# A layer's low-rank factors in fp32 on halves of TensorE's array

## The chip, the cores and the metric

The kernel runs on one core of a Trainium2 chip. The time is the device time of one execution in microseconds (us), and a run is given as the median of several. A core has TensorE (PE in the rows, with its weight loads as PEld), VectorE (DVE), ScalarE (ACT), GpSimd (POOL) and SyncE (SP), which run side by side and wait for one another with semaphores. A product (MATMUL) needs its weights loaded into the array first (LDWEIGHTS). PSUM, the memory that products write, has eight banks of 512 fp32 columns.

## What is computed

Two layers on 1024 tokens of 512 values. The second layer's first step is a dense map plus low-rank factors that depend on the batch element: 32 elements of 32 tokens, each picks one of the adapters by its index.

```python
def _L1_cond_ref(x, adapter_mapping, W, b, lora_As, lora_Bs):   # x (32,32,512), R = 16
    base_out = jnp.einsum('bti,oi->bto', x, W) + b
    A = lora_As[adapter_mapping]                                # (32, 512, 16)
    Bm = lora_Bs[adapter_mapping]                               # (32, 16, 512)
    lora_h = jnp.einsum('bti,bir->btr', x, A)
    lora_out = jnp.einsum('btr,bro->bto', lora_h, Bm)
    return base_out + lora_out * 2.0
def _L1_ffn_ref(x, W_gate, W_up, W_down):                       # 512 -> 1792 -> 512
    h = silu(x @ W_gate.T) * (x @ W_up.T)
    return h @ W_down.T
x = x + _L0_ffn_ref(_L0_cond_ref(x, ...), ...)
x = x + _L1_ffn_ref(_L1_cond_ref(x, ...), ...)
```

## The kernel before

Everything is held transposed: features on the 128 partitions (four tiles of 128, `KT`), tokens along the free dimension in two halves of 512 (`NH`, index n). Layer 0's weights are made first, then x1, the input of the second layer, is summed into `x` by VectorE (`x1_sum`, L774) out of banks 0 to 3 for the first half of the tokens and 4 to 7 for the second.

Most products take the place of an fp32 product by three of the type fp32r: ScalarE writes a rounded copy (`_hi`), VectorE the rest (`_lo`), and `three` (L974 to L976) adds hi*hi, hi*lo and lo*hi. Products of plain fp32 data are also possible; the first layer has some (L903, L991).

The low-rank part treats eight batch elements at once: 8 x 16 = 128 adapter columns g against the 256 tokens (`TG`) of those elements. Product A (L1022) makes all 128 x 256 combinations for two groups, 512 columns in bank 3 (or 7) together. VectorE multiplies by a mask (`low_mask`, L790), which keeps for each token only its own element's 16 rows and holds the factor 2, into `ad_m`; ScalarE and VectorE split that into `ad_mhi` and `ad_mlo`. Product B (L1035) then contracts the 128 adapter rows into the 128 outputs of bank m. In the trace the names of the x tiles are shortened to `x_hi`, `x_lo`, and the tiles `w1_hi`, `w1_lo` to `w_hi`, `w_lo`.

The order of each engine is written out by hand, one program per engine. TensorE does for each half n: A (24 products of 256 columns), then for each of the four output tiles m twelve W1 products of 512 columns and six B products of 256. `c_done` rises once per tile m. ScalarE takes each finished bank with its bias into `c_hi` (L435), VectorE the rest into `c_lo` (L800). The gate and up products (L1050, L1051) and the down products (L1083, L1085) follow; they need `c_lo` of the first half at their start, and the first down products need that of the second (they reuse banks 4 to 7). Before x1 comes, ScalarE copies the gathered factors (`ad_hi` L408, `bd_hi` L412) and VectorE makes their rests (`ad_lo` L760, `bd_lo` L766); the raw tiles share their place with `x1_hi`, so `x1_high` (L423) starts behind them. SyncE and GpSimd issue the transfers.

Of the kernel before, what the change touches and what calls it, by code (L numbers as in the profile page):

```python
# [5 lines left out]
F32 = mybir.dt.float32  # L6
F32R = mybir.dt.float32r
# [8 lines left out]
P = 128  # L16
# [22 lines left out]
TG = GB * TB  # L39
M = 1792  # L40
MT = M // P

LAST_SLOT = 2

# [6 lines left out]
C_N = C_BM + TG  # L51
# [11 lines left out]
def build_program(nc, a, out):  # L63
    ctx = ExitStack()
    with ctx:
        def sb(name, shape, dt, stack=ctx):
            return stack.enter_context(nc.sbuf_tensor(name, shape, dt))
# [48 lines left out]
        ad_m = sb("ad_m", [P, 2 * TG], F32)  # L116
        ad_mhi = sb("ad_mhi", [P, 2 * TG], F32R)
        ad_mlo = sb("ad_mlo", [P, 2 * TG], F32R)
# [11 lines left out]
        (w2t_hi, w2t_lo), (bd_hi, bd_lo) = zone(  # L130
            "zone_w2t", 2 * KT * D,
            [("w2t_hi", [P, KT - 1, D], F32R), ("w2t_lo", [P, KT - 1, D], F32R)],
            [("bd_hi", [P, NG, D], F32R), ("bd_lo", [P, NG, D], F32R)])


        (above,), (w01_hi, w01_lo), (ad_hi, ad_lo) = zone(
# [3 lines left out]
            [("ad_hi", [P, KT, D], F32R), ("ad_lo", [P, KT, D], F32R)])  # L140
# [42 lines left out]
                 "w2t_lo_made", "row_made", "x_hi_made", "x_lo_made", "w1_hi_made", "w1_lo_made", "bd_hi_made",  # L183
                 "bd_lo_made", "ad_hi_made", "ad_lo_made", "wc_done", "wc_hi_made", "wc_lo_made", "x1_done",
                 "x1_made", "x1_hi_made", "x1_lo_made", "low_done", "ad_m_made", "ad_mhi_made", "ad_mlo_made",
# [83 lines left out]
        def _(act):  # L269
# [134 lines left out]
            for k in range(KT):  # L404
                if k == 0:
                    act.wait_ge(ad_in, 16 * (B // 2))
                    act.wait_ge(ad_late_in, 16 * (B // 2))
                act.activation(ad_hi[:, k, :].rearrange("p (b r) -> p b r", r=R1), ad_raw[:, :, k * R1:(k + 1) * R1],  # L408
                               ACT.Copy).then_inc(s["ad_hi_made"], 1)
            for g in range(NG):  # L410
                act.wait_ge(bd_in[g], 16)
                act.activation(bd_hi[:, g, :], bd_raw[:, g, :], ACT.Copy).then_inc(s["bd_hi_made"], 1)  # L412
# [4 lines left out]
            act.wait_ge(s["ad_lo_made"], KT)  # L417
            act.wait_ge(s["bd_lo_made"], NG)
# [6 lines left out]

            def low_high(n):
                act.wait_ge(s["ad_m_made"], n + 1)
                if n:
                    act.wait_ge(s["c_done"], KT)
                act.activation(ad_mhi[:, :], ad_m[:, :], ACT.Copy).then_inc(s["ad_mhi_made"], 1)  # L430
# [9 lines left out]
            low_high(0)  # L440
# [4 lines left out]
            low_high(1)  # L445
# [63 lines left out]
        def _(dve):  # L509
# [248 lines left out]
            for k in range(KT):  # L758
                dve.wait_ge(s["ad_hi_made"], k + 1)
                dve.tensor_tensor(ad_lo[:, k, :].rearrange("p (b r) -> p b r", r=R1), ad_raw[:, :, k * R1:(k + 1) * R1],  # L760
                                  ad_hi[:, k, :].bitcast(F32).rearrange("p (b r) -> p b r", r=R1), ALU.subtract
                                  ).then_inc(s["ad_lo_made"], 1)

            for g in range(NG):
                dve.wait_ge(s["bd_hi_made"], g + 1)
                dve.tensor_tensor(bd_lo[:, g, :], bd_raw[:, g, :], bd_hi[:, g, :].bitcast(F32), ALU.subtract  # L766
                                  ).then_inc(s["bd_lo_made"], 1)

# [14 lines left out]
            def low_mask(n):  # L783

                dve.wait_ge(mask_in, 16)
                dve.wait_ge(s["low_done"], n + 1)
                if n:
# [6 lines left out]
                dve.tensor_tensor(ad_mlo[:, :], ad_m[:, :], ad_mhi[:, :].bitcast(F32), ALU.subtract  # L794
                                  ).then_inc(s["ad_mlo_made"], 1)
# [86 lines left out]
        def _(pe):  # L882
# [234 lines left out]
def host_constants(np):  # L1117
    con = np.zeros((P, C_N), np.float32)
    con[:, C_ID:C_ID + P] = np.eye(P)
    rows, toks = np.arange(P)[:, None], np.arange(TG)[None, :]  # L1120
    con[:, C_BM:C_BM + TG] = np.where(rows // R1 == toks // TB, LORA1, 0.0)
# [49 lines left out]
```

## Time and profile before

| | us |
|---|---|
| median of 3 runs | 246.65 |
| lowest, highest | 246.16, 246.80 |
| the profiled execution | 246.08 |
| its span, first to last instruction | 244.4 |
| TensorE busy in the span | 240.1 |
| VectorE busy, ScalarE busy | 112.5, 110.8 |

The span is what the trace covers; about 1.7 us of the profiled execution lie around it. Times in rows are in us from the span's start unless marked ns. A product's own duration contains its way through the array, so products that stream one behind the other overlap in the rows; the distance of their starts is the time that each takes from the stream.

### The profile page before, as it was taken

The page shows a single profiled execution, that of the slowest core. Times are in us where ns is not written, and L with a number is a line of the kernel's source. Part 1 is how long each engine was busy: PE and PEld are TensorE (multiplying, and loading weights), DVE is VectorE, ACT ScalarE, POOL GpSimd, SP SyncE. Part 2 cuts the span into 40 slices and gives each one's busy share as a digit, 9 for nine tenths or more (in the row PEclk, how much of TensorE's full clock was granted, in tenths as well). Part 3 has the DMA queues.
Part 4 walks back from the last instruction along what each step waited for, and adds up shares of the span by engine and source line. Part 5 has one row for each costly group of instructions (what it writes and reads, how often), then busy time and mean ns, then how long its engine had stood idle before and what let it go on. Part 6 is the DMA issues. An engine that isn't in the chain of part 4 may idle for free.

```text
span 244.4 us, 3308 instructions
## 1 busy us (share of the span) xinstructions
PE 240.1 (98%) x1074; PEld 194.1 (79%) x1074; DVE 112.5 (46%) x215; ACT 110.8 (45%) x213; POOL 18.6 (8%) x30
## 2 busy tenths in 40 slices
PE   8999999999999999999999999999999999999994
PEld 3476788888898888888888888888888888888883
DVE  4999899698213224322222433226323333222254
ACT  3787997653225135433443344334443443344230
POOL 1435454000000000000000000000000000000000
PEclk9999999999999999999999999999999999999999
DMA  6997249970000000000000000000300000000004
GB/s 178 279 343 221 57 73 409 392 248 0 0 0 3 0 0 0 3 0 0 0 0 0 0 0 0 0 0 35 138 1 0 0 0 0 0 0 3 0 0 172
DMA packets 10335, 15.60 MB, mean 64 GB/s; under 512 B 3604, under 2 KB 5652, under 8 KB 10324
## 3 DMA queue, kind: packets, MB, share of 16 engines
q1 hardware_dynamic: 9204, 13.77, 17.3%
q0 software_dynamic: 832, 1.57, 1.9%
q10 hardware_dynamic: 288, 0.12, 0.2%
q8 instruction: 5, 0.08, 0.2%
q14 instruction: 6, 0.05, 0.1%
HBM read 13.37 MB, written 2.10 MB: 63 GB/s over the span
## 4 chain that ended last, share of the span: by engine, by line
PE 96%; DVE 2%; issue 1%; DVEq 0%
PE bank L1051 21%; PE bank L1050 21%; PE bank L1083 10%; PE bank L1085 10%; PE bank L975 9%; PE bank L974 9%; PE bank L976 9%; PE bank L935 2%; PE bank L991 1%; PE bank L887 1%; PE bank L943 1%; PE bank L1059 1%; PE bank L1058 1%; PE bank L903 1%; DVE q L600 1%
## 5 line engine op out<-in xcount | busy, mean ns | idle before, releaser
L1051 PE MATMUL bank<-c_lo,gu_w 128*128 128x512 f32 x224 | 87.2, 389 | 0.0
L1050 PE MATMUL bank<-c_hi,gu_w 128*128 128x512 f32 x224 | 87.1, 389 | 0.0
L832 DVE TENSOR_TENSOR h<-gact,bank 128x512 f32<-128x512 f32 x27 | 18.6, 688 | 85.4 <-PE bank L1051 84.4
L1050 PEld LDWEIGHTS bank<-c_hi,gu_w 128*128 128x128 f32 x224 | 42.1, 188 | 8.7
L1051 PEld LDWEIGHTS bank<-c_lo,gu_w 128*128 128x128 f32 x224 | 42.0, 188 | 8.7
L1083 PE MATMUL bank<-h_hi,d_w 128*128 128x512 f32 x104 | 40.5, 389 | 0.0
L1085 PE MATMUL bank<-h_lo,d_w 128*128 128x512 f32 x104 | 40.5, 389 | 0.0
L482 ACT ACTIVATE gact<-bank 128x512 f32<-128x512 f32 x27 | 16.1, 598 | 43.8 <-PE bank L1051 43.8
L488 ACT ACTIVATE h_hi<-h 128x512 fp32r<-128x512 f32 x27 | 17.1, 632 | 40.1 <-DVE h L832 40.1
L836 DVE TENSOR_TENSOR h_lo<-h,h_hi 128x512 fp32r<-128x512 f32 x27 | 18.7, 692 | 9.8 <-ACT h_hi L488 9.8
L1083 PEld LDWEIGHTS bank<-h_hi,d_w 128*128 128x128 f32 x104 | 19.5, 188 | 4.0
L1085 PEld LDWEIGHTS bank<-h_lo,d_w 128*128 128x128 f32 x104 | 19.5, 188 | 4.1
L453 ACT ACTIVATE gu_w<-wg_raw 128x512 fp32r (+1 forms) x28 | 17.4, 622 | 0.0
L459 ACT ACTIVATE gu_w<-wu_raw 128x512 fp32r (+1 forms) x28 | 17.2, 616 | 0.0
L800 DVE SCALAR_TENSOR_TENSOR c_lo<-bank,bias,c_hi 128x512 fp32r<-128x512 f32 x8 | 6.0, 751 | 20.1 <-ACT c_hi L435 20.1
L435 ACT ACTIVATE c_hi<-bank,bias 128x512 fp32r<-128x512 f32 x8 | 5.5, 690 | 18.4 <-PE bank L976 18.4
L974 PE MATMUL bank<-x_hi,w_hi 128*128 128x512 f32 x32 | 12.6, 392 | 0.0
L975 PE MATMUL bank<-x_lo,w_hi 128*128 128x512 f32 x32 | 12.5, 392 | 0.0
L974 PE MATMUL bank<-x_hi,wc_hi 128*128 128x512 f32 x32 | 12.4, 389 | 0.0
L975 PE MATMUL bank<-x_lo,wc_hi 128*128 128x512 f32 x32 | 12.4, 389 | 0.0
L976 PE MATMUL bank<-x_hi,wc_lo 128*128 128x512 f32 x32 | 12.4, 389 | 0.0
L976 PE MATMUL bank<-x_hi,w_lo 128*128 128x512 f32 x32 | 12.4, 389 | 0.0
(148 smaller groups left out, 293.1 us busy)
## 6 DMA issues: line engine op xcount, KB each, us to landing
x<-in_x SPq DMA_DIRECT2D x4, 512.0 KB, 11.4
out_t<-x SPq DMA_DIRECT2D x8, 256.0 KB, 2.1
wg_raw<-in_wg SPq DMA_DIRECT2D x1, 1792.0 KB, 8.6
wu_raw<-in_wu SPq DMA_DIRECT2D x1, 1792.0 KB, 14.0
wd_raw<-in_wd SPq DMA_DIRECT2D x1, 1792.0 KB, 19.9
w<-in_w SPq DMA_DIRECT2D x4, 256.0 KB, 4.0
w_raw<-in_w SPq DMA_DIRECT2D x1, 1024.0 KB, 15.1
q<-in_q SPq DMA_DIRECT2D x1, 512.0 KB, 5.7
```

The lines of the kernel that those rows point to most:

```text
L453: act.activation(gu_w[:, parity, 0, :, :], wg_raw[:, :, bass.ds(col, P)], ACT.Copy).then_inc(s["gu_w_made"], 1)
L459: act.activation(gu_w[:, parity, 1, :, :], wu_raw[:, :, bass.ds(col, P)], ACT.Copy).then_inc(s["gu_w_made"], 1)
L488: act.activation(h_hi[:, parity, :], h[:, parity, :], ACT.Copy).then_inc(s["h_hi_made"], 1)
L832: dve.tensor_tensor(h[:, parity, :], gact[:, parity, :], bank[2 * parity + 1][:, :], ALU.mult).then_inc(s["h_made"], 1)
L836: dve.tensor_tensor(h_lo[:, parity, :], h[:, parity, :], h_hi[:, parity, :].bitcast(F32), ALU.subtract).then_inc(s["h_lo_made"], 1)
L974: pe.matmul(dst, w_hi, v_hi, start=start, stop=False)
L975: pe.matmul(dst, w_hi, v_lo, start=False, stop=False)
L976: return pe.matmul(dst, w_lo, v_hi, start=False, stop=stop)
L1050: pe.matmul(bank[2 * parity + part][:, :], w, c_hi[:, k, tok], start=(k == 0), stop=False)
L1051: mm = pe.matmul(bank[2 * parity + part][:, :], w, c_lo[:, k, tok], start=False, stop=(k == KT - 1))
L1083: pe.matmul(bank[KT + m][:, :], w, h_hi[:, parity, :], start=first, stop=False, skip_group_check=True)
L1085: mm = pe.matmul(bank[KT + m][:, :], w, h_lo[:, parity, :], start=False, stop=last, skip_group_check=True)
```

## The change

A and B of the second layer's low-rank part are now each one fp32 product per piece in place of three fp32r ones, and each call uses half of the array. For A the 128 adapter columns of a group are cut into two halves of 64 (`HR`), each against the 128 tokens (`HT`) of its own four elements: two calls that use the column halves of the array, and write the partition halves of the same 128 columns of the bank. The combinations of one half's adapters with the other half's tokens are no longer made, so the masked tile has 256 columns in place of 512. For B the 64 adapter rows of a half stand in a row half of the array, and each call adds to 128 tokens of bank m; the two row halves that follow each other in the program write to different banks (`HALVES`), and a semaphore `half_added` keeps the second pass over a bank behind the first. B now stands behind the W1 products of all four tiles m, so `c_done` rises four times at the end of each half. The lo copies are gone, and their waits with them.

```diff
+HB = GB // 2
+HR = HB * R1
+HT = HB * TB
+HALVES = ((1, 0), (3, 2), (0, 1), (2, 3))
...
-                act.activation(ad_hi[:, k, :].rearrange("p (b r) -> p b r", r=R1), ad_raw[:, :, k * R1:(k + 1) * R1],
-                               ACT.Copy).then_inc(s["ad_hi_made"], 1)
+                act.activation(ad[:, k, :].rearrange("p (b r) -> p b r", r=R1), ad_raw[:, :, k * R1:(k + 1) * R1],
+                               ACT.Copy).then_inc(s["ad_made"], 1)
...
             act.wait_ge(s["w1_lo_made"], KT)
-            act.wait_ge(s["ad_lo_made"], KT)
-            act.wait_ge(s["bd_lo_made"], NG)
+            act.wait_ge(s["ad_made"], KT)
+            act.wait_ge(s["bd_made"], NG)
...
-                dve.tensor_tensor(ad_lo[:, k, :].rearrange("p (b r) -> p b r", r=R1), ad_raw[:, :, k * R1:(k + 1) * R1],
-                dve.tensor_tensor(bd_lo[:, g, :], bd_raw[:, g, :], bd_hi[:, g, :].bitcast(F32), ALU.subtract
...
-                if n:
-                    dve.wait_ge(s["ad_mlo_made"], 1)
-                mask = con[:, C_BM:C_BM + TG].unsqueeze(1).to_broadcast([P, 2, TG])
+                mask = con[:, C_BM:C_BM + HT].unsqueeze(1).to_broadcast([P, 2, HT])
                 dve.tensor_tensor(ad_m[:, :].rearrange("p (g t) -> p g t", g=2),
-                                  bank[KT * n + 3][:, :].rearrange("p (g t) -> p g t", g=2), mask, ALU.mult
+                                  bank[KT * n + 3][:, 0:2 * HT].rearrange("p (g t) -> p g t", g=2), mask, ALU.mult
                                   ).then_inc(s["ad_m_made"], 1)
-                dve.wait_ge(s["ad_mhi_made"], n + 1)
-                dve.tensor_tensor(ad_mlo[:, :], ad_m[:, :], ad_mhi[:, :].bitcast(F32), ALU.subtract
...
             for n in range(NH):
-                pe.wait_ge(s["x1_lo_made"], (n + 1) * KT)
-
+                pe.wait_ge(s["x1_made"], (n + 1) * KT)
+                pe.wait_ge(s["ad_made"], KT)
                 for gg in range(2):
                     g = 2 * n + gg
                     for k in range(KT):
-                        mm = three(bank[KT * n + 3][:, gg * TG:(gg + 1) * TG], ad_hi[:, k, g * P:(g + 1) * P],
-                                   ad_lo[:, k, g * P:(g + 1) * P], x1_hi[:, k, g * TG:(g + 1) * TG],
-                                   x1_lo[:, k, g * TG:(g + 1) * TG], k == 0, k == KT - 1)
+                        for h in range(2):
+                            rows, tok = slice(h * HR, (h + 1) * HR), n * N + gg * TG + h * HT
+                            mm = pe.matmul(bank[KT * n + 3][rows, gg * HT:(gg + 1) * HT],
+                                           ad[:, k, g * P + h * HR:g * P + (h + 1) * HR], x[:, k, tok:tok + HT],
+                                           start=(k == 0), stop=(k == KT - 1))
                 mm.then_inc(s["low_done"], 1)
+                pe.wait_ge(s["x1_lo_made"], (n + 1) * KT)
                 for m in range(KT):
...
-                    pe.wait_ge(s["ad_mlo_made"], n + 1)
-                    for gg in range(2):
-                        g = 2 * n + gg
-                        mm = three(bank[KT * n + m][:, gg * TG:(gg + 1) * TG], bd_hi[:, g, m * P:(m + 1) * P],
-                                   bd_lo[:, g, m * P:(m + 1) * P], ad_mhi[:, gg * TG:(gg + 1) * TG],
-                                   ad_mlo[:, gg * TG:(gg + 1) * TG], False, gg == 1)
-                    mm.then_inc(s["c_done"], 1)
+                pe.wait_ge(s["bd_made"], NG)
+                for i, places in enumerate(HALVES):
+                    if i >= 2:
+                        pe.wait_ge(s["half_added"], 4 * n + 2 * (i - 1))
                     for gg in range(2):
                         g = 2 * n + gg
+                        for h in range(2):
+                            m, rows, tok = places[h], slice(h * HR, (h + 1) * HR), gg * TG + h * HT
+                            mm = pe.matmul(bank[KT * n + m][:, tok:tok + HT], bd[rows, g, m * P:(m + 1) * P],
+                                           ad_m[rows, gg * HT:(gg + 1) * HT], start=False, stop=(i >= 2 and gg == 1))
+                            if gg == 1:
+                                mm.then_inc(s["c_done" if i >= 2 else "half_added"], 1)
```

What stands on TensorE around the first half's low-rank part, before: A goes straight from the x1 products of bank 7 into bank 3, and the first B block follows the W1 products of bank 0 (12 there, the last shown) and precedes those of bank 1.

```order
L976 MATMUL bank7<-x_hi,wc_lo 128x512
L974 MATMUL bank3<-x1_hi,ad_hi 128x256 [waits x1_lo_made]
L975 MATMUL bank3<-x1_lo,ad_hi 128x256
L976 MATMUL bank3<-x1_hi,ad_lo 128x256
...
L976 MATMUL bank0<-x1_hi,w1_lo 128x512
L974 MATMUL bank0<-ad_mhi,bd_hi 128x256 [waits ad_mlo_made]
L975 MATMUL bank0<-ad_mlo,bd_hi 128x256
L976 MATMUL bank0<-ad_mhi,bd_lo 128x256
```

The same place in the changed kernel (its lines have other numbers: `three` is L954 to L956, A is L1004, B is L1025). A row with fp32 operands stands for one call.

```order
L1004 MATMUL bank3<-x,ad 64x128 [waits ad_made,x1_made]
L1004 MATMUL bank3<-x,ad 64x128 x15
L954 MATMUL bank0<-x1_hi,w1_hi 128x512 [waits x1_lo_made]
...
L956 MATMUL bank3<-x1_hi,w1_lo 128x512
L1025 MATMUL bank1<-ad_m,bd 128x128 [waits bd_made]
L1025 MATMUL bank0<-ad_m,bd 128x128
...
L1025 MATMUL bank3<-ad_m,bd 128x128
L1025 MATMUL bank2<-ad_m,bd 128x128
...
L1025 MATMUL bank0<-ad_m,bd 128x128 [waits half_added]
L1025 MATMUL bank1<-ad_m,bd 128x128
```

A is sixteen calls of 128 columns in place of 24 products of 256, and all sixteen calls of B have moved behind the 48 W1 products, in pairs over two banks; the wait for `ad_m_made` before bank 3's W1 products stays where it was.

On ScalarE, between x1 and the gate weights, before:

```order
L423 ACTIVATE x1_hi<-x 128x512 [waits x1_made] x7
L430 ACTIVATE ad_mhi<-ad_m 128x512 [waits ad_m_made]
L435 ACTIVATE c_hi<-bank0,bias1 128x512 [waits c_done,bias_in]
...
L435 ACTIVATE c_hi<-bank3,bias1 128x512 [waits c_done]
L430 ACTIVATE ad_mhi<-ad_m 128x512 [waits c_done,ad_m_made]
L453 ACTIVATE gu_w<-wg_raw 128x512 [waits gate_up_in]
```

and after:

```order
L427 ACTIVATE x1_hi<-x 128x512 [waits x1_made] x7
L433 ACTIVATE c_hi<-bank0,bias1 128x512 [waits c_done,bias_in]
...
L433 ACTIVATE c_hi<-bank3,bias1 128x512 [waits c_done]
L449 ACTIVATE gu_w<-wg_raw 128x512 [waits gate_up_in]
```

The two `ad_mhi` copies are gone; the order of the rest is the same, and each `c_hi` still waits for a `c_done`, which TensorE now gives later.

## Rows read from the trace of the kernel before

**Rows 1.** The page: busy us and share of each engine; the chain by engine.

```profile
PE 240.1 (98%) x1074; PEld 194.1 (79%) x1074; DVE 112.5 (46%) x215; ACT 110.8 (45%) x213; POOL 18.6 (8%) x30
...
PE 96%; DVE 2%; issue 1%; DVEq 0%
```

**Rows 2.** Waits of TensorE, whole run: who was waited for, total, times, longest.

```profile
PE bank L887 <- PEq L1164: 0.9, 1, 0.9
PE bank L922 <- ACT diag_fixed L296: 0.2, 1, 0.2
```

**Rows 3.** Stretches: length, busy us (instructions) of each engine, granted clock, DMA.

```profile
55.27:58.14 2.87, 2.87 (x25) 2.87 (x24) 2.77 (x6) 1.33 (x3) 0.00 (x0) 1.00 0.00 0
58.14:60.89 2.75, 2.75 (x15) 2.21 (x13) 1.86 (x3) 0.63 (x1) 0.00 (x0) 1.00 0.00 0
...
55.27:88.70 33.43, 33.43 (x193) 29.45 (x192) 11.27 (x17) 9.47 (x16) 0.00 (x0) 1.00 0.00 0
```

**Rows 4.** Groups of instructions by line and shape: busy us, mean ns of one.

```profile
L974 PE MATMUL bank<-x_hi,ad_hi 128*128 128x256 f32 x16 | 4.5, 283 | 0.0
```

**Rows 5.** Timeline, TensorE and its loads, start of A: start, length in us.

```profile
55.27 0.28 PE L974 MATMUL bank<-x_hi,ad_hi 128*128 128x256 f32 x1
55.27 0.19 PEld L975 LDWEIGHTS bank<-x_lo,ad_hi 128*128 128x128 f32 x1
```

**Rows 6.** Timeline of TensorE's products: B, A of the second half, gate, down.

```profile
60.89 0.28 PE L974 MATMUL bank<-ad_mhi,bd_hi 128*128 128x256 f32 x1
...
61.48 0.28 PE L976 MATMUL bank<-ad_mhi,bd_lo 128*128 128x256 f32 x1
61.60 0.40 PE L974 MATMUL bank<-x_hi,w_hi 128*128 128x512 f32 x1
...
71.98 0.28 PE L974 MATMUL bank<-x_hi,ad_hi 128*128 128x256 f32 x1
...
74.86 0.40 PE L974 MATMUL bank<-x_hi,w_hi 128*128 128x512 f32 x1
...
88.70 0.40 PE L1050 MATMUL bank<-c_hi,gu_w 128*128 128x512 f32 x1
...
95.98 0.39 PE L1083 MATMUL bank<-h_hi,d_w 128*128 128x512 f32 x1
```

**Rows 7.** The chain, 21 to 26 us: start, length, the fp32 products of L991.

```profile
22.02 3.43 PE bank L991 x8
```

**Rows 8.** All products of L903 (fp32, full array): ns min/median/max.

```profile
L903 PE MATMUL bank<-lora x8: 592/592/697, 5.8 to 9.4; 128*128 128x512 f32 x8
```

**Rows 9.** Timeline 6.6 to 8.6 us, products and loads; L911 uses 32 rows.

```profile
6.65 1.02 PE L903 MATMUL bank<-lora 128*128 128x512 f32 x2
7.60 0.43 PE L911 MATMUL bank<-place,ones 32*128 32x64 f32 x2
7.96 0.70 PE L903 MATMUL bank<-lora 128*128 128x512 f32 x1
7.60 0.29 PEld L911 LDWEIGHTS bank<-place,ones 32*128 32x128 f32 x2 [0.76 <-issue]
7.96 0.30 PEld L903 LDWEIGHTS bank<-lora 128*128 128x128 f32 x2
```

**Rows 10.** Timeline of ScalarE and VectorE at the evacuations and the first h.

```profile
61.86 0.69 ACT L435 ACTIVATE c_hi<-bank,bias 128x512 fp32r<-128x512 f32 x1 [1.89 <-PE bank L976]
...
88.90 0.69 ACT L435 ACTIVATE c_hi<-bank,bias 128x512 fp32r<-128x512 f32 x1 [2.77 <-PE bank L976]
90.80 0.60 ACT L482 ACTIVATE gact<-bank 128x512 f32<-128x512 f32 x1 [1.21 <-PE bank L1051]
...
89.63 0.75 DVE L800 SCALAR_TENSOR_TENSOR c_lo<-bank,bias,c_hi 128x512 fp32r<-128x512 f32 x1 [2.71 <-ACT c_hi L435]
92.65 0.69 DVE L832 TENSOR_TENSOR h<-gact,bank 128x512 f32<-128x512 f32 x1 [2.27 <-PE bank L1051]
...
94.04 0.69 DVE L836 TENSOR_TENSOR h_lo<-h,h_hi 128x512 fp32r<-128x512 f32 x1 [0.36 <-ACT h_hi L488]
```

More of the change, by code:

```diff
@@ L50 @@
 C_BM = C_OWN + CODES
-C_N = C_BM + TG
+C_N = C_BM + HT
 FIXED = 5
@@ L115, in build_program @@
         w1_lo = sb("w1_lo", [P, KT, D], F32R)
-        ad_m = sb("ad_m", [P, 2 * TG], F32)
-        ad_mhi = sb("ad_mhi", [P, 2 * TG], F32R)
-        ad_mlo = sb("ad_mlo", [P, 2 * TG], F32R)
+        ad_m = sb("ad_m", [P, 2 * HT], F32)
         def zone(name, size, *uses):
@@ L127, in zone @@
             return got
-        (w2t_hi, w2t_lo), (bd_hi, bd_lo) = zone(
+        (w2t_hi, w2t_lo), (bd,) = zone(
             "zone_w2t", 2 * KT * D,
             [("w2t_hi", [P, KT - 1, D], F32R), ("w2t_lo", [P, KT - 1, D], F32R)],
-            [("bd_hi", [P, NG, D], F32R), ("bd_lo", [P, NG, D], F32R)])
-        (above,), (w01_hi, w01_lo), (ad_hi, ad_lo) = zone(
+            [("bd", [P, NG, D], F32)])
+        (above,), (w01_hi, w01_lo), (ad,) = zone(
             "zone_above", 2 * KT * D,
@@ L139, in build_program @@
             [("w01_hi", [P, KT, D], F32R), ("w01_lo", [P, KT, D], F32R)],
-            [("ad_hi", [P, KT, D], F32R), ("ad_lo", [P, KT, D], F32R)])
+            [("ad", [P, KT, D], F32)])
         (w0, q, w2t, dsb), (w01,), (wc_hi, wc_lo, wd_raw), (gu_w, d_w) = zone(
@@ L182, in build_program @@
                  "levels", "w2t_made", "coded_made", "quant", "w01_hi_made", "w01_lo_made", "w2t_hi_made",
-                 "w2t_lo_made", "row_made", "x_hi_made", "x_lo_made", "w1_hi_made", "w1_lo_made", "bd_hi_made",
-                 "bd_lo_made", "ad_hi_made", "ad_lo_made", "wc_done", "wc_hi_made", "wc_lo_made", "x1_done",
-                 "x1_made", "x1_hi_made", "x1_lo_made", "low_done", "ad_m_made", "ad_mhi_made", "ad_mlo_made",
+                 "w2t_lo_made", "row_made", "x_hi_made", "x_lo_made", "w1_hi_made", "w1_lo_made", "bd_made",
+                 "ad_made", "wc_done", "wc_hi_made", "wc_lo_made", "x1_done",
+                 "x1_made", "x1_hi_made", "x1_lo_made", "low_done", "ad_m_made", "half_added",
                  "c_done", "c_hi_made", "c_lo_made", "gu_w_made", "d_w_made", "gate_done", "up_done",
@@ L407, in _ @@
                     act.wait_ge(ad_late_in, 16 * (B // 2))
-                act.activation(ad_hi[:, k, :].rearrange("p (b r) -> p b r", r=R1), ad_raw[:, :, k * R1:(k + 1) * R1],
-                               ACT.Copy).then_inc(s["ad_hi_made"], 1)
+                act.activation(ad[:, k, :].rearrange("p (b r) -> p b r", r=R1), ad_raw[:, :, k * R1:(k + 1) * R1],
+                               ACT.Copy).then_inc(s["ad_made"], 1)
             for g in range(NG):
                 act.wait_ge(bd_in[g], 16)
-                act.activation(bd_hi[:, g, :], bd_raw[:, g, :], ACT.Copy).then_inc(s["bd_hi_made"], 1)
+                act.activation(bd[:, g, :], bd_raw[:, g, :], ACT.Copy).then_inc(s["bd_made"], 1)
             act.activation(spare[:, 1:2], ones[:, 0:1], ACT.Silu)
             act.wait_ge(s["w1_lo_made"], KT)
-            act.wait_ge(s["ad_lo_made"], KT)
-            act.wait_ge(s["bd_lo_made"], NG)
+            act.wait_ge(s["ad_made"], KT)
+            act.wait_ge(s["bd_made"], NG)
             def x1_high(i):
@@ L424, in x1_high @@
                                ).then_inc(s["x1_hi_made"], 1)
-            def low_high(n):
-                act.wait_ge(s["ad_m_made"], n + 1)
-                if n:
-                    act.wait_ge(s["c_done"], KT)
-                act.activation(ad_mhi[:, :], ad_m[:, :], ACT.Copy).then_inc(s["ad_mhi_made"], 1)
             def c_high(i):
@@ L439, in _ @@
                 x1_high(i)
-            low_high(0)
             act.wait_ge(bias_in, 32)
@@ L444, in _ @@
                 c_high(m)
-            low_high(1)
             act.wait_ge(gate_up_in, 32)
@@ L756, in _ @@
                                   ).then_inc(s["w1_lo_made"], 1)
-            for k in range(KT):
-                dve.wait_ge(s["ad_hi_made"], k + 1)
-                dve.tensor_tensor(ad_lo[:, k, :].rearrange("p (b r) -> p b r", r=R1), ad_raw[:, :, k * R1:(k + 1) * R1],
[L761 to L765, printed above, removed]
-                dve.tensor_tensor(bd_lo[:, g, :], bd_raw[:, g, :], bd_hi[:, g, :].bitcast(F32), ALU.subtract
-                                  ).then_inc(s["bd_lo_made"], 1)
             def x1_sum(i):
@@ L786, in low_mask @@
                 dve.wait_ge(s["low_done"], n + 1)
-                if n:
-                    dve.wait_ge(s["ad_mlo_made"], 1)
-                mask = con[:, C_BM:C_BM + TG].unsqueeze(1).to_broadcast([P, 2, TG])
+                mask = con[:, C_BM:C_BM + HT].unsqueeze(1).to_broadcast([P, 2, HT])
                 dve.tensor_tensor(ad_m[:, :].rearrange("p (g t) -> p g t", g=2),
-                                  bank[KT * n + 3][:, :].rearrange("p (g t) -> p g t", g=2), mask, ALU.mult
+                                  bank[KT * n + 3][:, 0:2 * HT].rearrange("p (g t) -> p g t", g=2), mask, ALU.mult
                                   ).then_inc(s["ad_m_made"], 1)
-                dve.wait_ge(s["ad_mhi_made"], n + 1)
-                dve.tensor_tensor(ad_mlo[:, :], ad_m[:, :], ad_mhi[:, :].bitcast(F32), ALU.subtract
-                                  ).then_inc(s["ad_mlo_made"], 1)
             def c_low(i):
@@ L1119, in host_constants @@
     con[:, C_ID:C_ID + P] = np.eye(P)
-    rows, toks = np.arange(P)[:, None], np.arange(TG)[None, :]
-    con[:, C_BM:C_BM + TG] = np.where(rows // R1 == toks // TB, LORA1, 0.0)
+    rows, toks = np.arange(P)[:, None] % HR, np.arange(HT)[None, :]
+    con[:, C_BM:C_BM + HT] = np.where(rows // R1 == toks // TB, LORA1, 0.0)
     tri = np.tril(np.ones((CODES, CODES - 1)))
```

## The prediction

> **What bounds the kernel now.** I read the page's busy shares and chain first: TensorE (PE) is busy 98% of the 244.4 us span and carries 96% of the chain that ended last [rows 1]. Then PE's waits: in the whole run it waits 0.9 us and 0.2 us, both in the first eleven microseconds [rows 2]. So after that nothing can get shorter except PE's own stream, and whatever is taken off VectorE (DVE) or ScalarE (ACT) gains nothing by itself. The granted clock is 1.00 over the stretch that changes, its upper level of 2.4 GHz [rows 3]. What counts is the distance from one PE start to the next, not the "mean ns of one", which contains the way through the array: a 256-column product lasts 283 ns in the groups [rows 4] but 24 of them take 2.87 us, 0.12 us apart [rows 3].
>
> **What goes.** The low product A of the first token half runs from 55.27 to 58.14, 2.87 us for 24 products; that of the second half from 71.98 to 74.86, 2.88 us. Between two blocks of W1 products stands one B block of six: 60.89 to 61.60, 0.71 us, and there are eight. Sum 2.87 + 2.88 + 8 x 0.71 = **11.43 us**, all on the chain [rows 1, 6]. That is 96 products at 0.119 us.
>
> **What comes.** 64 calls in fp32. An fp32 call is two instructions: the four fp32 calls of L991 are eight rows and take 3.43 us, 0.429 us for 512 columns [rows 7]. A 128-column instruction is a quarter, 0.107 us of streaming. A and B are 32 calls each, so 64 instructions each, 128 in all.
>
> What no row shows is two products in the two halves of the array at once. The bounds come from the nearest rows. At the low end both halves stream together, always: 128 x 0.107 / 2 = 6.85 us. With no overlap and loads hidden: 128 x 0.107 = 13.7 us. At the high end each instruction costs what the two of L911 do (two products over 32 rows of the array, 64 columns, where the weight load isn't hidden): a union of 0.43 us less the last one's 0.27 is 0.16 us between starts, 128 x 0.16 = 20.5 us [rows 9]. I take the overlap, because the calls alternate between halves and share neither array half nor, in B, bank; and for the price of a slot in which two instructions run side by side I take the 0.119 us of the f32r products, the nearest row with a load under a stream of 0.107 us: 64 slots x 0.119 = **7.65 us**. In program order the two instructions of one call come together, so the second of half 0 runs beside the first of half 1, and the second of half 1 beside the first of the next call: still two to a slot.
>
> The array is also divided anew: full to columns, columns to full, full to rows, rows to columns, again to full and to rows, and back to full before the gate products, seven times. The trace has a division into rows at L911. The L903 product ahead of it starts at 7.08 (two in 1.02 us from 6.65, the last 0.592 long) and streams 0.43, to 7.51; L911's load starts at 7.60 and its stream 0.11 later, 7.71: 0.20 us lost. On the way back L911's second product ends at 8.03, less the 0.166 us way through the array (592 - 426 ns) 7.86; the next L903 product is 697 ns long where others are 592, it streams from 7.96 + 0.105 = 8.07: again 0.20 us [rows 8, 9]. For loads of half the columns I take 0.05 off, twice: 7 x 0.20 - 0.10 = **1.3 us**. Ends: 0 (a column division could be free) and 1.8 (0.25 each).
>
> The Trainium skill, page "TensorEngine Tiling (Array Packing)", section Key Properties, says that changing the tiling mode drains the array and that different tiles load and multiply in parallel. The bubbles of 0.20 us agree with the first; no row here shows the second. Without the first the sum would be 1.3 us better, without the second the last rival below holds.
>
> **Sum:** -11.43 + 7.65 + 1.3 = **-2.5 us**. The profiled execution took 246.08 us (span 244.4), the median of the three shown is 246.65; I take the difference off the median: **244.2 us**.
>
> **Edits at nothing, and what covers them.** DVE loses four ad_lo, four bd_lo and two ad_mlo, ACT two ad_mhi; no PE wait hung on them [rows 2]. The fp32 copies of ad and bd cost ACT what the f32r ones did. A's start now asks for x1_made, which DVE reaches before x1_lo_made. Behind the wait for ad_m before the fourth bank lie three blocks of 2.75 us [rows 3].
> The eight evacuations move: c_done now rises only at the end of each token half, so four c_hi (0.69) and four c_lo (0.75) stand in a bunch. For the first half, low_mask(1) is queued on DVE behind the c_lo: some 3.6 us after the end of B, while PE asks for it only after A and three blocks, 2 + 8.2 us. For the second half the bunch falls under the first gate and up products: these start at 88.70 and the first down product at 95.98, 7.3 us later [rows 6, 10]. The last c_lo would be done 4 x 0.69 + 0.75 = 3.5 us in; behind it wait SiLU (before at 90.80, 2.1 us in; now some 2.8) and h (before at 92.65, 3.95 us in, when the up product is done). h keeps its time, h_lo ended at 94.73, 1.2 us ahead of the down product. Nothing is late; if that cover were gone, 1 us.
> The half_added waits ask for the calls before last: one group of eight instructions lies between, 0.48 us, against 0.166 us through the array and about 0.1 to the semaphore's reader (a product that ends at 61.76 has its c_hi at 61.86) [rows 6, 10]. Hidden; if each of the four stalled it would be 0.1 us each.
>
> **Rivals.**
> 1. **The weight loads bound B, and it ends slower.** Place: L1025. L911's two loads fill 0.29 us, the last of them 0.18: 0.11 us from one to the next, for 32 rows; the full-array L903 loads at 7.96 fill 0.30 with 0.19 for the last, the same 0.11 [rows 8, 9]. So a load over 64 rows and 128 columns should be 0.11 too. Before it lay under one stream of 0.107 to 0.119; now two streams share that time, and if loads go one after the other there are 64 x 0.11 = 7.0 us for B. A's loads have half the columns, 0.055: with one load ahead of the running product, a call pair of A takes 107 + 53 + 107 + 53 ns, 0.080 an instruction, 5.1 us. Sum 7.0 + 5.1 + 1.3 - 11.43 = +2.0, **248.7 us**; with A at its full overlap (3.8) +0.7, 247.4 us. It decides from the point where an instruction of B costs over 0.10 us. For it: where loads lie under products, each starts when the product before it starts, and not earlier [rows 5]. Against: in a full array it could not. The Trainium skill, "TensorE: Matmul & The Clock Gate", section "LDWEIGHTS (loading the stationary operand)", has a load's time go by columns and not by rows; the 0.11 at 32 and at 128 rows agree.
> 2. **The halves don't run at once**: fp32 instructions go through one by one. 128 x 0.107 + 1.3 - 11.43 = +3.6, **250.3 us**; with the loads not hidden (0.16) +10.4, 257.0 us. For it: no row shows an overlap. Against: the program gives each call its own half.
> 3. **Only A gains, or only B**, the other streaming singly: 3.8 + 6.9 + 1.3 - 11.43 = +0.6, 247.2 us.
>
> **How the numbers follow.** Forecast 0.40 (its own range 243.1, with 6.85 us and 1.0 for the divisions, to 245.4), rival 1 0.33, rival 2 0.17, rival 3 0.10. A measurement of this kernel can tell about 0.3%, 0.7 us, from no change. Rivals 1 and 3 at their cheap ends fall within it: 0.13. Slower by more: 0.45, faster 0.42, the last being the forecast and a little of rival 1 without the cost of the divisions. The range reaches from the forecast's low end to beyond rival 1 and leaves out rival 2: 243.2 to 249.3.
>
> **What would show it.** Starts of L1004 and L1025 0.055 to 0.06 us apart, A of about 2.0 us and B of 2.0 us a half; each of the seven divisions with 0.2 us without a stream; 48 W1 products in a row at 0.227. Rival 1: L1025 at 0.107 to 0.11 while L1004 is below 0.085. Rival 2: both at 0.107 or more. Wrong in another way: a PE wait at L1025 for half_added, at the fourth bank for ad_m, or at the first down product for c_lo.

## The result and the profile after

| | before | after |
|---|---|---|
| median, us | 246.73 (246.16 to 247.02, 4 runs) | 242.89 (242.63 to 243.27, 4 runs) |
| the profiled execution, its span | 246.08, 244.4 | 243.27, 241.6 |

The ratio of the times is 0.9853, 95% interval 0.9836 to 0.9870: the changed kernel is 1.5% faster, some 3.6 us (the two medians differ by 3.84), where 2.5 us were forecast and the low end of the stated range was 243.2. All executions here had a mean granted clock of 0.998 to 1.000 but two, one of ten in the experiment on A (0.853, 269.83 us), which its ratio leaves out, and the probe of loads (0.971).

The page of the changed kernel, busy us and chain by engine, answers to [rows 1]; under it TensorE's waits of the whole run, which answer to [rows 2].

```profile
PE 237.3 (98%) x1106; PEld 189.7 (79%) x1106; DVE 104.9 (43%) x205; ACT 108.8 (45%) x211; POOL 19.6 (8%) x30
...
PE 96%; DVE 2%; issue 1%; DVEq 0%
```
```profile
PE bank L867 <- PEq L1154: 0.9, 1, 0.9
PE bank L902 <- ACT diag_fixed L300: 0.2, 1, 0.2
```

Nothing has changed in what bounds the kernel: TensorE's own stream. It waits where it waited before, so the difference must lie in how long its products take. The stretches of the changed kernel between the first A product and the first gate product (length, busy us and count of each engine, granted clock, DMA), beside [rows 3]:

```profile
55.72:57.81 2.09, 2.09 (x34) 1.83 (x33) 2.09 (x4) 0.87 (x2) 0.00 (x0) 1.00 0.00 0
57.81:68.72 10.91, 10.91 (x48) 8.82 (x48) 1.36 (x3) 0.40 (x1) 0.00 (x0) 1.00 0.00 0
68.72:72.80 4.08, 4.08 (x66) 3.70 (x66) 1.57 (x3) 2.29 (x4) 0.00 (x0) 1.00 0.01 4
72.80:83.71 10.91, 10.91 (x48) 8.82 (x48) 1.48 (x3) 2.21 (x5) 0.00 (x0) 1.00 0.00 0
83.71:85.89 2.18, 2.18 (x34) 1.97 (x33) 0.00 (x0) 0.45 (x1) 0.00 (x0) 1.00 0.00 0
55.72:85.89 30.17, 30.17 (x226) 25.15 (x225) 6.50 (x11) 6.22 (x11) 0.00 (x0) 1.00 0.00 1
```

They are A, the W1 products, B with the next A, W1, B. The whole is 30.17 us where it was 33.43 [rows 3]: **3.26 us less**. A and B with all that the divisions of the array cost are 2.09 + 4.08 + 2.18 = 8.35 us in place of 11.43. The W1 products are 10.91 us a half; before, the half from 58.14 to 71.27 held them and three B blocks:

```profile
58.14:71.27 13.13, 13.13 (x69) 11.12 (x67) 4.11 (x6) 2.70 (x4) 0.00 (x0) 1.00 0.00 0
```

13.13 - 3 x 0.71 = 11.0 us, so each half also saves 0.1 us.

TensorE's timeline of the changed kernel (start and length in us; a row with a count is a run of products) at these places, answers to [rows 6]:

```profile
55.49 0.39 PE L956 MATMUL bank<-x_hi,wc_lo 128*128 128x512 f32 x1
55.81 1.97 PE L1004 MATMUL bank<-x,ad 128*64 128x128 f32 x32
57.70 0.50 PE L954 MATMUL bank<-x_hi,w_hi 128*128 128x512 f32 x1
58.04 0.40 PE L955 MATMUL bank<-x_lo,w_hi 128*128 128x512 f32 x1
...
68.49 0.39 PE L956 MATMUL bank<-x_hi,w_lo 128*128 128x512 f32 x1
68.81 2.06 PE L1025 MATMUL bank<-ad_m,bd 64*128 64x128 f32 x32
70.79 1.97 PE L1004 MATMUL bank<-x,ad 128*64 128x128 f32 x32
72.69 0.50 PE L954 MATMUL bank<-x_hi,w_hi 128*128 128x512 f32 x1
```

and the durations of all products and loads of A, in ns (min/median/max):

```profile
L1004 PEld LDWEIGHTS bank<-x,ad x64: 132/137/137, 55.8 to 72.4; 128*64 128x64 f32 x64
L1004 PE MATMUL bank<-x,ad x64: 272/273/323, 55.8 to 72.5; 128*64 128x128 f32 x64
```

How these are read: 32 instructions in 1.97 us, the last 0.27 long, are 1.70 us for 31 starts, **0.055 us an instruction**, while one alone streams 0.107. Two are always under way: they start as a pair, 0.007 us apart, and I call the time from one pair to the next a slot. Rows from the middle of A and of B, away from the longer first instructions, give its size:

```profile
56.18 1.48 PE L1004 MATMUL bank<-x,ad 128*64 128x128 f32 x24
69.13 1.62 PE L1025 MATMUL bank<-ad_m,bd 64*128 64x128 f32 x26
```

12 pairs of A: (1.48 - 0.27 - 0.01) / 11 = 0.109 us a slot. 13 pairs of B: (1.62 - 0.27 - 0.01) / 12 = 0.112 us. A division of the array shows as a hole: the last x1 product starts at 55.49 and would be followed at 55.72; A's first starts at 55.81 and its 323 ns say that it streams 0.05 later, 55.86. Back to the full array, the first W1 product is 0.50 us long where others have 0.39 to 0.40, so it streams from 57.81, while A's last one ends its stream at 57.61.

The bunch of evacuations that the change makes at the end of the second half, on ScalarE and VectorE, answers to [rows 10]; below it TensorE at the first down product:

```profile
85.44 2.42 ACT L433 ACTIVATE c_hi<-bank,bias 128x512 fp32r<-128x512 f32 x4 [10.43 <-PE bank L1025]
87.99 0.60 ACT L478 ACTIVATE gact<-bank 128x512 f32<-128x512 f32 x1
...
86.16 2.73 DVE L780 SCALAR_TENSOR_TENSOR c_lo<-bank,bias,c_hi 128x512 fp32r<-128x512 f32 x4 [11.88 <-ACT c_hi L433]
89.85 0.69 DVE L812 TENSOR_TENSOR h<-gact,bank 128x512 f32<-128x512 f32 x1 [0.96 <-PE bank L1041]
...
91.23 0.69 DVE L816 TENSOR_TENSOR h_lo<-h,h_hi 128x512 fp32r<-128x512 f32 x1 [0.36 <-ACT h_hi L484]
```
```profile
93.17 0.39 PE L1073 MATMUL bank<-h_hi,d_w 128*128 128x512 f32 x1
```

The gate products stream from 85.89. c_lo ends at 88.89, 3.0 us in; h starts 3.96 us in, as before; h_lo ends at 91.92, 1.25 us ahead of the down product. The cover held.

### The profile page after: what moved, and what is told of

It reads as the page before. It is cut to its first block, busy times and chain, and to the rows that moved or that the text cites. A ratio compares the mean times of both kernels' runs of the same rounds, so it can differ in the third digit from the quotient of the medians.

```text
span 241.6 us, 3361 instructions
## 1 busy us (share of the span) xinstructions
PE 237.3 (98%) x1106; PEld 189.7 (79%) x1106; DVE 104.9 (43%) x205; ACT 108.8 (45%) x211; POOL 19.6 (8%) x30
## 4 chain that ended last, share of the span: by engine, by line
PE 96%; DVE 2%; issue 1%; DVEq 0%
PE bank L1040 21%; PE bank L1041 21%; PE bank L1075 10%; PE bank L1073 10%; PE bank L954 7%; PE bank L956 7%; PE bank L955 7%; PE bank L915 2%; PE bank L1025 2%; PE bank L1004 2%; PE bank L971 1%; PE bank L867 1%; PE bank L883 1%; PE bank L923 1%; PE bank L1049 1%
## 5 line engine op out<-in xcount | busy, mean ns | idle before, releaser
L780 DVE SCALAR_TENSOR_TENSOR c_lo<-bank,bias,c_hi 128x512 fp32r<-128x512 f32 x8 | 5.5, 746 | 23.8 <-ACT c_hi L433 23.8
L433 ACT ACTIVATE c_hi<-bank,bias 128x512 fp32r<-128x512 f32 x8 | 4.8, 688 | 22.7 <-PE bank L1025 22.7
L954 PE MATMUL bank<-x_hi,w_hi 128*128 128x512 f32 x32 | 12.7, 396 | 0.0
L956 PE MATMUL bank<-x_hi,w_lo 128*128 128x512 f32 x32 | 12.5, 389 | 0.0
L954 PE MATMUL bank<-x_hi,wc_hi 128*128 128x512 f32 x32 | 12.4, 389 | 0.0
L956 PE MATMUL bank<-x_hi,wc_lo 128*128 128x512 f32 x32 | 12.4, 389 | 0.0
```

What stands on the lines that cost most here:

```text
L954: pe.matmul(dst, w_hi, v_hi, start=start, stop=False)
L956: return pe.matmul(dst, w_lo, v_hi, start=False, stop=stop)
```

## The experiments

The theory after the result: two halves of the array load and stream at once, every slot of 0.109 us (A) or 0.112 us (B) holds two instructions; seven divisions of the array take back 1.3 us. Rivals: the gain comes from fp32 in place of three products and from the crossed combinations that are no longer made; weight loads go one after the other and would set a floor; the divisions cost nothing. Each experiment is the changed kernel with one edit, but for the first, which repeats it, and the last, which has two. A table at the end of this section sets them side by side.

**The changed kernel again.**

> The changed kernel unaltered, timed again beside the kernel before. In the trace TensorE's stretch from the first A product to the first gate product became 3.26 us shorter (33.43 to 30.17). If that is the whole gain, the difference of the medians is 3.3 us, ratio 0.987. If something outside the stretch also became faster, as the earlier ratio of 0.9853 would have it, 3.6 us or more.

Measured: 243.37 us, ratio 0.9860, interval 0.9824 to 0.9896. Together with the first measurement's 0.9853 it can't tell 0.987 (3.3 us) from 3.6 us; both intervals hold 0.987. So the stretch of 3.26 us is enough to explain the gain, and that something else became faster isn't shown. The two profiled executions differ by 2.8 us of span because in the later one the first-layer products ran later, by 0.4 us already 8 us after the start: the last x1 product starts at 55.49 there and at 55.04 before. In this third one it starts at 55.58, and in the experiments below, in which TensorE's program up to there is the same, at 54.81 to 56.00. This part, which the change leaves alone, moves by 1.2 us from one execution to another.

**A, one column half at a time.**

```diff
-                for gg in range(2):
-                    g = 2 * n + gg
-                    for k in range(KT):
-                        for h in range(2):
+                for h in range(2):
+                    for gg in range(2):
+                        g = 2 * n + gg
+                        for k in range(KT):
```

> Product A with the same 32 calls, but all calls of one column half before those of the other; nothing else. Theory (two halves stream at once): the overlap goes, 64 instructions at 0.107 us in place of 0.0545, +3.3 us against the changed kernel, about 246.2 us, starts of L1004 0.107 us apart. Rival (the gain is that fp32 needs fewer passes and that the crossed combinations are left out, not the overlap): no change, 242.9 us.

**B, one row half at a time.**

```diff
-                for i, places in enumerate(HALVES):
-                    if i >= 2:
-                        pe.wait_ge(s["half_added"], 4 * n + 2 * (i - 1))
+                for h in range(2):
+                    for m in range(KT):
+                        if h:
+                            pe.wait_ge(s["half_added"], 4 * n + m + 1)
...
```

> Product B with the same 32 calls, but for each token half all four banks on one row half, then all four on the other. Theory: overlap gone, 64 instructions at 0.107 us in place of 0.0545, +3.3 us, about 246.2 us. Rival (B would be as fast in any order): 242.9 us. A spacing above 0.107 would say that weight loads of a row half are not hidden under its own stream.

Measured: 245.65 us (ratio to before 0.9959, interval 0.9939 to 0.9978) and 245.63 us (0.9969, interval 0.9952 to 0.9987). TensorE's timeline, A of the first and B of the second:

```profile
55.13 3.33 PE L1004 MATMUL bank<-x,ad 128*64 128x128 f32 x32
```
```profile
68.22 3.50 PE L1025 MATMUL bank<-ad_m,bd 64*128 64x128 f32 x32
```

The same 32 instructions take 3.33 us in place of 1.97 and 3.50 in place of 2.06: 1.36 and 1.44 us a token half, 2.7 and 2.9 us in all. The overlap is real and each half of the change lives on it; with either taken away about 1 us of the gain is left. Added up, an estimate, the two lose 5.6 us, more than the 3.3 gained. These kernels keep fp32 and leave the crossed combinations out as before, so the rival that these are the gain falls too. Rows from the middle of the first piece of each:

```profile
55.51 1.15 PE L1004 MATMUL bank<-x,ad 128*64 128x128 f32 x9
68.43 1.28 PE L1025 MATMUL bank<-ad_m,bd 64*128 64x128 f32 x10
```

One half alone costs (1.15 - 0.27) / 8 = 0.110 us an instruction of A (0.109 in the steps between single starts) and (1.28 - 0.27) / 9 = 0.112 of B. By the expectation's own sign, B's spacing above 0.107 says that a row half's load is not wholly hidden under its stream.

Both losses came out below the 3.3 us expected. 31 starts at 0.107 would be 3.3 us from first to last, and there are 3.06. TensorE's loads of A in three windows of 0.5 us each (a row has all that touch the window) show where the rest is:

```profile
55.51 0.68 PEld L1004 LDWEIGHTS bank<-x,ad 128*64 128x64 f32 x6
```
```profile
56.49 0.74 PEld L1004 LDWEIGHTS bank<-x,ad 128*64 128x64 f32 x10
```
```profile
57.53 0.68 PEld L1004 LDWEIGHTS bank<-x,ad 128*64 128x64 f32 x6
```

At 56.5, where the program goes from one half to the other, there are ten where there are six elsewhere: products of the second half start while some of the first half's are still to come. The starts of the products agree: a second sequence with the same steps of 0.109 begins at 56.49, with a product 324 ns long as the first of A is, while three more of the first sequence follow up to 56.82. The rows don't name the half; that the second sequence is the other half is read from this. So instructions a few ahead of their turn are taken up if their half is free, and the one change of half still overlaps.

**fp32 without halves.** A and B as fp32 products of the full array over 256 tokens, with the full mask.

```diff
-                        for h in range(2):
-                            rows, tok = slice(h * HR, (h + 1) * HR), n * N + gg * TG + h * HT
-                            mm = pe.matmul(bank[KT * n + 3][rows, gg * HT:(gg + 1) * HT],
...
+                        mm = pe.matmul(bank[KT * n + 3][:, gg * TG:(gg + 1) * TG], ad[:, k, g * P:(g + 1) * P],
+                                       x[:, k, g * TG:(g + 1) * TG], start=(k == 0), stop=(k == KT - 1))
```

> fp32 in place of three fp32r products for A and B, but on the full array with 256 tokens per call, no halves and no divisions of the array; B stays behind all W1 products. Theory: 64 instructions of 0.214 us, 13.7 us in place of the 8.36 of the changed kernel: +5.3 us, 248.2 us, so 1.5 to 2.0 us slower than before. Rival (fp32 and the missing copies are the gain): below 246.7 us.

Measured: 248.32 us, ratio 1.0064, interval 1.0040 to 1.0087: 5 us above the changed kernel and 1.6 above the one before. A takes

```profile
55.36 3.61 PE L1002 MATMUL bank<-x,ad 128*128 128x256 f32 x16
```

that is (3.61 - 0.39) / 15 = 0.215 an instruction (twice the 0.107 of 128 columns, and little more), 3.4 us for A where the three fp32r products took 2.87. fp32 with the copies on DVE and ACT gone is a loss without the halves; the rival falls.

**Four more divisions.** A's second group stands behind the first W1 block.

```diff
+                low_group(0)
                 pe.wait_ge(s["x1_lo_made"], (n + 1) * KT)
                 for m in range(KT):
+                    if m == 1:
+                        low_group(1).then_inc(s["low_done"], 1)
                     if m == KT - 1:
                         pe.wait_ge(s["ad_m_made"], n + 1)
```

> The changed kernel with A's second group of 256 tokens behind the first W1 block, so that the array is divided and undivided once more per token half, four changes more in all; every product the same. Theory (each change costs 0.15 us into column halves and 0.20 us back to the full array): 2 x 0.35 = +0.7 us, 243.7 us. Rival (a change drains nothing that counts, the gaps in the trace are there for another reason): 243.0 us.

Measured: 243.41 us beside 246.23 of before in the same session, ratio 0.9895, interval 0.9874 to 0.9917, against 0.9853 and 0.9860 of the changed kernel: some 0.9 us more, which contains the moving start; TensorE's stretch around the low-rank part is 0.75 us longer. The trace prices it: the last product before the second group, the group, the first after it.

```profile
58.83 0.39 PE L956 MATMUL bank<-x_hi,w_lo 128*128 128x512 f32 x1
59.15 1.09 PE L1004 MATMUL bank<-x,ad 128*64 128x128 f32 x16
60.17 0.50 PE L954 MATMUL bank<-x_hi,w_hi 128*128 128x512 f32 x1
```

From 59.06 (58.83 + 0.227) to 60.28 (60.17 + 0.105) is 1.22 us for 16 instructions whose 8 slots are 0.87: 0.35 us for a pair of divisions. The drains are a cost, as expected.

**What a load costs alone.** Eight sequences behind the last product, with 32 moving columns so that the load decides. Their results go nowhere; the time of the run (258.04 us) says nothing.

```diff
...
+            for i in range(8):
+                pe.matmul(bank[0][:, 0:32], bd[0:HR, 0, 0:P], ad_m[0:HR, 0:32], start=True, stop=True)
+            for i in range(8):
+                for h in range(2):
+                    probe_row(i, h)
...
```

> The changed kernel, and behind the last down product eight sequences of fp32 products with 32 moving columns, so short that the weight load decides: full array; one row half; the row halves in turn; one column half; the column halves in turn; then one row half with 128 columns; then fp32r products with full loads and 256 and 128 columns. Their results are not used and the run's time says nothing. Theory (a load goes by its columns and those of the two halves run at once): 0.107 us an instruction in the full array and in one row half, 0.055 with the row halves in turn; 0.055 in one column half, 0.027 with the column halves in turn. Rival (loads go one after the other whichever half they are for): 0.107 with the row halves in turn, 0.055 with the column halves in turn. The fp32r products: 0.119 us at 256 columns; at 128 the same if the load sets it, 0.066 if the stream does.

TensorE's timeline, one window from the middle of each sequence, away from the changes between them: L1107 full array, L1120 one row half, L1110 the row halves in turn, L1125 one column half, L1114 the column halves in turn (the x29), L1130 a row half with 128 columns, L1132 and L1134 fp32r with 256 and 128. Under it the stretches with the granted clock (the column behind POOL's).

```profile
238.09 1.39 PE L1107 MATMUL bank<-ad_m,bd 128*128 128x32 f32 x11
239.88 1.39 PE L1120 MATMUL bank<-ad_m,bd 64*128 64x32 f32 x11
...
242.24 2.53 PE L1110 MATMUL bank<-ad_m,bd 64*128 64x32 f32 x21
245.36 1.25 PE L1125 MATMUL bank<-ad_m,bd 128*64 128x32 f32 x10
...
246.78 1.79 PE L1114 MATMUL bank<-ad_m,bd 128*64 128x32 f32 x29
249.27 2.98 PE L1130 MATMUL bank<-ad_m,bd 64*128 64x128 f32 x13
252.77 1.48 PE L1132 MATMUL bank<-w_lo,w_hi 128*128 128x256 f32 x6
254.58 1.48 PE L1134 MATMUL bank<-w_lo,w_hi 128*128 128x128 f32 x6
```
```profile
238.00:240.00 2.00, 2.00 (x21) 1.96 (x19) 0.69 (x1) 0.00 (x0) 0.00 (x0) 1.00 0.94 349
240.00:242.00 2.00, 2.00 (x21) 2.00 (x21) 0.00 (x0) 0.00 (x0) 0.00 (x0) 0.82 0.17 59
242.00:244.00 2.00, 2.00 (x23) 2.00 (x22) 0.00 (x0) 0.00 (x0) 0.00 (x0) 0.50 0.00 0
```

The time from start to start is (length less the last one's own) / (count - 1). At clock 1.00 the full array costs (1.39 - 0.28) / 10 = 0.111 us and one row half (1.39 - 0.27) / 10 = 0.112. From 242 on the clock is at its lower level, 0.50 or 1.2 GHz, and the other six are to be compared with one another. The row halves in turn cost (2.53 - 0.40) / 20 = 0.107 an instruction, so 0.213 from one to the next in the same half. One column half costs (1.25 - 0.29) / 9 = 0.107, the two in turn (1.79 - 0.29) / 28 = 0.054. So a load goes by its columns, at this level 0.213 us for 128 and 0.107 for 64, and **the loads of two halves run at once**, by rows and by columns alike: one after the other they would cost twice what the sequences in turn show. The rival of serial loads falls. The row halves in turn ran only at the lower level here; at full clock B of the changed kernel shows the same, two loads of 128 columns in a slot of 0.112.

Two more readings. At full clock an instruction in one row half costs 0.112 with 32 columns, and 0.112 with 128 in B's serial version: with a quarter of the stream nothing is gained. So in B the load sets the slot, and its 0.112 is the price of a load of 128 columns; in A, with loads of half the columns, the slot is 0.109. And L1130 costs (2.98 - 0.42) / 12 = 0.213, the fp32r products (1.48 - 0.415) / 5 = 0.213 with 256 columns and with 128: with half the columns nothing falls, so at 128 columns their stream no longer sets the time, and 0.213 is what a load of 128 columns costs at this level. The 0.013 us by which an fp32r product of 256 columns lies above its stream at full clock doesn't show here; where it comes from stays open.

**A in column quarters.** If two pieces run at once, four may; no run so far shows it.

```diff
-                        for h in range(2):
-                            rows, tok = slice(h * HR, (h + 1) * HR), n * N + gg * TG + h * HT
+                        for h in range(4):
+                            rows, tok = slice(h * QR, (h + 1) * QR), n * N + gg * TG + h * QT
...
```

> A in column quarters: 32 adapter columns (two batch elements) against their 64 tokens in each of four calls, in place of two calls of 64 by 128; the mask product spreads its 128 columns over the 256 that B reads. Theory (quarters run at once too): a slot falls from 0.109 to about 0.055 us at the same number of slots, 32 x 0.055 = -1.7 us, 241.3 us. Rival (so many short instructions meet a floor of issue, 256 products and loads in 3.5 us): no gain, 243.0 us.

Measured: 241.51 us beside 246.23, ratio 0.9810, interval 0.9783 to 0.9836. A, twice as many instructions, takes

```profile
55.30 1.10 PE L1008 MATMUL bank<-x,ad 128*32 128x64 f32 x64
```

(1.10 - 0.22) / 63 = 0.014 an instruction: 0.87 us less a token half than with halves, as the theory has it.

**One section.** A of both halves, then B of both, behind the first W1 block. B opens the banks and W1 adds to them.

```diff
+                    if (n, m) == (0, 1):
+                        low(0)
+                        low(1)
+                        high(0)
+                        high(1)
...
```

> A of both token halves, then B of both, in one section behind the first W1 block; B opens the banks and W1 adds to them. Three changes of the array's division in place of seven, and c_done rises per bank again. Theory: 8.36 us become 7.0 + 0.5, -0.8 us, 242.2 us. Rival (a new wait: A of the second half asks for x1_made of all eight, which came 2.0 us behind the end of the x1 products, or B for the mask product): 243.0 us or more, with a wait of TensorE in the trace.

Measured: 242.31 us beside 246.23, ratio 0.9831, interval 0.9808 to 0.9854, no new wait of TensorE. The section:

```profile
58.72 0.39 PE L1040 MATMUL bank<-x_hi,w_lo 128*128 128x512 f32 x1
59.04 3.71 PE L1003 MATMUL bank<-x,ad 128*64 128x128 f32 x64
62.69 3.84 PE L1017 MATMUL bank<-ad_m,bd 64*128 64x128 f32 x64
66.46 0.50 PE L1036 MATMUL bank<-x_hi,w_hi 128*128 128x512 f32 x1
```

From 58.95 to 66.57 are 7.62 us for what takes 8.35 in the changed kernel: 0.73 us for four divisions fewer.

**Both together.** The two edits above in one kernel.

> A in column quarters and A and B of both token halves in one section, together. The quarters alone brought the ratio to 0.981 and the one section alone to 0.983, the change itself 0.986. Theory (the two gains lie in different terms, slots and divisions, and add up): 0.986 - 0.005 - 0.003 = 0.978, 241 us beside 246.5. Rival (with A at half its time, B of the first half comes up while VectorE still makes its mask product, a new wait): the ratio stays at 0.980 or above and TensorE shows a wait before B.

Measured: **240.18 us** (240.05 to 241.02) beside 246.75, ratio 0.9740, interval 0.9714 to 0.9766, no new wait of TensorE. It beats both kernels of this case. The ratio is a little better than the 0.978 expected, which was itself put together from three measured ratios with intervals of 0.002 to 0.004 each way; in the traces the two steps add up.

**All side by side.** The first 55 us move from run to run, so the traces are compared behind them: the start of the last x1 product, the time from there until the first gate product streams (its start, and what its length has above 0.389 us), the difference to the changed kernel, and from there to the end of the span. All in us.

| | last x1 product | to the first gate product | against changed | to the end |
|---|---|---|---|---|
| before | 55.04 | 33.67 | +3.26 | 155.68 |
| changed | 55.49 | 30.41 | | 155.69 |
| changed again | 55.58 | 30.41 | 0.00 | 155.68 |
| A, one half at a time | 54.81 | 33.14 | +2.73 | 155.68 |
| B, one half at a time | 54.90 | 33.28 | +2.87 | 155.70 |
| fp32 without halves | 55.13 | 35.83 | +5.42 | 155.68 |
| four more divisions | 54.86 | 31.16 | +0.75 | 155.68 |
| A in quarters | 54.98 | 28.68 | -1.73 | 155.69 |
| one section | 56.00 | 29.63 | -0.77 | 155.66 |
| both together | 55.74 | 27.91 | -2.49 | 155.67 |

Every kernel ends as long after its first gate product as the one before, within 0.04 us, so all that the edits do lies in the middle columns, and the two last steps are -1.73 - 0.77 = -2.50, measured together as -2.49.

## Why the prediction was off

- **What bounds the kernel, what goes.** Right: 11.43 us of TensorE's stream went, nothing else moved the end.
- **What comes, the slots: this term failed.** "64 slots x 0.119 = 7.65 us". The overlap was there as taken, though no row stood behind it, but the price of a slot was read from the fp32r rows, and their 0.013 us above the stream does not belong to fp32: the slots cost 0.109 us in A and 0.112 in B, 32 x 0.109 + 32 x 0.112 = 7.1 us, 0.6 us less. The row that would have told was there: a quarter of an fp32 product of L991 is 0.107 with all that it costs [rows 7]; a slot of A costs 0.002 more.
- **The divisions.** "1.3 us": 8.35 less the slots' 7.1 is 1.3, and a pair of divisions into columns and back is 0.35 us in the experiment. Right. The lower end of "0" was never near.
- **Left out of the sum.** The W1 products in one piece are 0.2 us shorter. The rows had it: the 12 W1 products behind A take 2.75 us [rows 3] where 12 at 0.227 are 2.72. W1 products start anew behind an A or B block eight times before and twice after, so six times 0.03 us went. With it and the measured 8.35 for slots and divisions the sum is -11.43 + 8.35 - 0.2 = -3.3 us, 243.4 us. That is the 3.26 us of the traces.
- **The range.** Its low end was taken at 243.2, where the text's own low bounds gave 243.1, and nothing was allowed for the start of the kernel, which by itself moves some 1.2 us from run to run, or for the median of three runs. The measured 242.89 lies 0.3 us below, and 0.5 below what the corrected sum gives; behind the first gate product the traces don't differ, so that rest lies in the start. Both ends of the range had to carry that, not only the cases. The forecast's own high end, 245.4, has no working: 7.65 with 1.8 for the divisions gives 244.7.
- **Rival 1** (loads bound B): half wrong in mechanism. The price of one load, 0.11 us whatever its rows, was right and is measured again at 0.111 and 0.112, and it does set B's slot, 0.112 against A's 0.109. The Trainium skill, "TensorE: Matmul & The Clock Gate", section "LDWEIGHTS (loading the stationary operand)", has it go by columns, and the runs agree (at the lower clock level 0.213 for 128, 0.107 for 64). But the step from there, that the loads of two halves follow one another, fell: in turn they cost half. That a load starts when the product before it starts, and not earlier, was read from rows of the full array and does not bind two halves.
- **Rival 2** (halves don't run at once): excluded by A and B with one half at a time. (It is the rival that the prediction means where it says that without parallel tiles "the last rival below holds".) **Rival 3** likewise: both gain. The Trainium skill, "TensorEngine Tiling (Array Packing)", section Key Properties, has both the drain at a change of mode and the parallel loads and products of different tiles; the trace now shows both, 0.15 to 0.20 us for the one and 0.055 us an instruction for the other.
- **Edits at nothing.** All held: the bunch of evacuations ended 3.0 us into the gate products (3.5 forecast), h came 3.96 us in (3.95 before), half_added and ad_m made no wait.
- **The chances.** 0.45 for slower was too much weight on a rival that rested on how loads queue, of which the trace of before had no row in a divided array.

## What to carry to other kernels

Where a piece of a product needs only part of the contraction or output rows (here half of the adapters needs only its own tokens), dividing the array pays by the number of pieces that fit side by side. On the whole array fp32 took 3.4 us for an A that three fp32r products do in 2.87; on halves it takes 1.97, and in quarters 1.10. A limit shows in B: each piece there still loads 128 columns, 0.112 us, so streams shorter than that would gain nothing. That is an estimate from the probe; B in quarters was not run. Pay for each change of division (0.15 to 0.20 us here), so gather the divided products of a kernel in one place, and alternate the pieces in the program. For the price of a new slot, take the row of the same data type, not the one that looks nearest in shape, and give the range the jitter of the start besides the cases.

## What was not expected of the hardware

- Loads of different pieces run at once, by rows and by columns: with row halves in turn an instruction with a load of 128 columns takes 0.056 us (B, two in 0.112), in one place 0.112.
- In a divided array instructions start ahead of their turn: around the one change of half in A's serial version ten loads touch a window of half a microsecond where six do elsewhere, and some three slots overlap.
- In quarters a product and its load cost 0.014 us together, while a single stream is 0.053 (half of the 0.107 of 128 columns, an estimate).
- The granted clock fell from 1.00 to its lower level of 0.50 (1.2 GHz) between 240 and 242 us in the probe of loads, though TensorE was never idle: before it fell it had run products of 32 columns, each behind a load of 128 columns, since 237.8. From start to start in one row half it was 0.112 us before and 0.213 after. A busy share of 100% in the profile does not say that the clock stays up.
